# Two context stages of a decoder: buffers, store order and instruction order

## The chip, the core and the metric

The kernel runs on one core of a Trainium2 chip. The metric is the device time of one execution in microseconds (us). Each of the core's engines has its own instruction queue, worked off in order: TensorE (PE; its weight loads are listed as PEld), VectorE (DVE), ScalarE (ACT), GpSimd (POOL) and SyncE (SP), which issues all transfers here. Engines wait for each other on semaphores.

## What is computed

The reference is a two-layer decoder on x (16 batches of 256 rows of 128) with a context ctx_768 (16 batches of 1601 rows of 96). Each layer has a self-attention part, a cross attention over the context and a mixture of experts. What matters here are the keys and values of the two cross attentions:

```python
k = (key_value @ Wk + bk).reshape(B, Nkv, H, D).transpose(0, 2, 1, 3)
v = (key_value @ Wv + bv).reshape(B, Nkv, H, D).transpose(0, 2, 1, 3)
attn = jnp.einsum('bhqd,bhkd->bhqk', q, k) * scale
```

with Nkv = 1601, H = 16 heads and D = 8.

## The kernel before

The kernel is a chain of stages with a barrier of all engines between them. `cross` runs once a layer: a norm, the query projection, `context_stage`, then `cross_attention`, which reads the keys and values from memory. So `context_stage` runs twice, under the names c0k and c1k, over the 16 batches n of the context. It splits the 1601 rows into 13 tiles of 128 (the last has 65) and these into four quads q of 4, 4, 4 and 1 tiles. For a batch it does this:

- SP loads the context rows into `cin` (L452 and L455; 1536 rows and 65).
- TensorE transposes the tiles of a quad into PSUM `tp` (L495); ScalarE copies the quad into `cT` (L522).
- TensorE projects a quad's keys into `kp` (L503) and its values into `vp` (L509). DVE adds the bias and writes keys to `full` (L563) and values to `vt` (L567).
- The keys, 128 x 1601 in f32, become three bf16 parts whose sum has the precision of f32: ScalarE rounds `full` to the high part (L530); GpSimd subtracts it into `rest` (L476); ScalarE rounds `rest` to the middle part (L533); GpSimd subtracts again, into `full` (L479); ScalarE rounds that to the low part (L536).
- SP stores the three parts to `k_ctx` (L442) and the values to `v_ctx` (L445).

`cin`, `cT`, `full`, `rest`, `parts` and `vt` have two buffers each, `tp`, `kp` and `vp` two banks each. Every engine's program is written by `over_pairs`: batches 0 and 1 and the last two as straight code, a loop over pairs between. The order on each queue is the order of the code: ScalarE takes copy (n+1, q) and a part of batch n in turn; TensorE takes all transposes of a batch, then all its projections; SP takes the load of batch n, the key store of n-2, its value store. DVE begins batch n when the low part of n-2 is there and the value store of n-2 has landed.

## Time and profile before

| what | us |
|---|---|
| median of 3 runs (lowest, highest) | 7086.99 (7079.01, 7087.08) |
| span of the profiled execution | 7062.9 |
| stage c0k, first issue to the next stage's first instruction | 244.2 |
| stage c1k, the same | 239.4 |

The profile is of one execution; its span goes from the first instruction to the last and leaves out what lies around it in the device time, 24.1 us against the median. In a row of the time order of instructions stand the start, the duration, the engine, the line, the operation, what it writes and reads, and in brackets how long the engine stood idle before it and for whom. The granted clock (PEclk) is a share of TensorE's 2.4 GHz; 0.50 is 1.2 GHz.

### The profile page before, as it was taken

The page shows a single profiled execution, that of the slowest core. Times are in us where ns is not written, and L with a number is a line of the kernel's source. Part 1 is how long each engine was busy: PE and PEld are TensorE (multiplying, and loading weights), DVE is VectorE, ACT ScalarE, POOL GpSimd, SP SyncE. Part 2 cuts the span into 40 slices and gives each one's busy share as a digit, 9 for nine tenths or more (in the row PEclk, how much of TensorE's full clock was granted, in tenths as well). Part 3 has the DMA queues.
Part 4 walks back from the last instruction along what each step waited for, and adds up shares of the span by engine and source line. Part 5 has one row for each costly group of instructions (what it writes and reads, how often), then busy time and mean ns, then how long its engine had stood idle before and what let it go on. Part 6 is the DMA issues. An engine that isn't in the chain of part 4 may idle for free. (4 is left out here: it accounts for less than half of the span.)

```text
span 7062.9 us, 139442 instructions
## 1 busy us (share of the span) xinstructions
PE 5536.5 (78%) x46679; PEld 2990.7 (42%) x46679; DVE 4746.6 (67%) x8810; ACT 3148.0 (45%) x4716; POOL 2122.0 (30%) x2723
## 2 busy tenths in 40 slices
PE   3686647688888865978498999996567699999759
PEld 2343425222222232434256888885525233333234
DVE  5464663699999954456656777763453699999644
ACT  0233424467767741223433444442214477777522
POOL 0101324467767740003026555542204100000000
PEclk6898978799999977989796888876778799999879
DMA  2220015322222210002243434331115322222200
GB/s 61 47 48 10 7 27 182 107 56 57 58 57 59 57 43 19 0 0 100 104 138 111 120 111 122 110 100 60 49 30 191 100 62 66 64 64 66 56 12 12
DMA packets 747531, 484.44 MB, mean 69 GB/s; under 512 B 516504, under 2 KB 682240, under 8 KB 741568
## 3 DMA queue, kind: packets, MB, share of 16 engines
q1 hardware_dynamic: 747200, 480.04, 24.0%
q8 instruction: 205, 3.36, 0.2%
q14 instruction: 126, 1.03, 0.0%
HBM read 282.34 MB, written 196.37 MB: 68 GB/s over the span
## 5 line engine op out<-in xcount | busy, mean ns | idle before, releaser
L1481 ACT ACTIVATE c0a_raised<-c0a_sb 128x1024 f32<-128x1024 f32 (+1 forms) x832 | 836.5, 1025 | 321.7 <-PE c0a_sb L1293 317.4
L1246 POOL TENSOR_SCALAR c0a_prob<-c0a_raised 128x1024 f32<-128x1024 f32 (+1 forms) x832 | 864.7, 1039 | 382.3 <-ACT c0a_raised L1481 349.2
L1481 ACT ACTIVATE c1a_prob<-c1a_sb 128x1024 f32<-128x1024 f32 (+1 forms) x832 | 828.5, 1029 | 204.5 <-PE c1a_sb L1293 200.7
L1369 DVE TENSOR_REDUCE c0a_pmax<-c0a_sa 128x2 f32<-128x802 f32 (+1 forms) x704 | 697.1, 990 | 68.9 <-PE c0a_sa L1261 64.6
L1369 DVE TENSOR_REDUCE c1a_pmax<-c1a_sa 128x2 f32<-128x802 f32 (+1 forms) x704 | 698.3, 992 | 66.2 <-PE c1a_sa L1261 62.1
L1261 PE MATMUL c0a_sa<-c0a_K,c0a_Q 48*128 48x401 bf16 (+1 forms) x2048 | 475.1, 351 | 188.2 <-DVE c0a_pmax L1369 104.5
L1261 PE MATMUL c1a_sa<-c1a_K,c1a_Q 48*128 48x401 bf16 (+1 forms) x2048 | 465.5, 345 | 104.5 <-DVE c1a_pmax L1369 49.6
L1312 PE MATMUL c0a_pv<-c0a_prob,c0a_V 128*9 128x256 f32 x6656 | 530.9, 390 | 4.7 <-POOL c0a_prob L1246 4.1
L1312 PE MATMUL c1a_pv<-c1a_prob,c1a_V 128*9 128x256 f32 x6656 | 518.0, 382 | 0.7 <-issue 0.5
L1261 PEld LDWEIGHTS c0a_sa<-c0a_K,c0a_Q 48*128 48x128 bf16 x2048 | 130.0, 94 | 678.3 <-DVE c0a_pmax L1369 335.1
L2997 PE MATMUL dd_lb<-dd_src 64*128 64x128 f32 (+1 forms) x3584 | 360.4, 348 | 37.7 <-POOL dd_src L2980 15.2
L1293 PE MATMUL c0a_sb<-c0a_Q,c0a_K 51*128 51x256 bf16 (+1 forms) x3328 | 380.0, 277 | 0.8 <-ACT c0a_raised L1481 0.8
L3188 DVE COPY_PREDICATED dd_AB<-dd_keys_mask,dd_lb 128x512 f32<-128x512 int32 x320 | 287.7, 958 | 138.0 <-PE dd_lb L2997 128.0
L1293 PE MATMUL c1a_sb<-c1a_Q,c1a_K 51*128 51x256 bf16 (+1 forms) x3328 | 375.9, 272 | 0.9 <-ACT c1a_prob L1481 0.9
L1374 DVE TENSOR_REDUCE c0a_pmax<-c0a_sa 128x1 f32<-128x401 f32 (+1 forms) x640 | 361.5, 565 | 12.3 <-PE c0a_sa L1261 10.1
L1374 DVE TENSOR_REDUCE c1a_pmax<-c1a_sa 128x1 f32<-128x401 f32 (+1 forms) x640 | 362.7, 567 | 5.1 <-PE c1a_sa L1261 2.0
L1261 PEld LDWEIGHTS c1a_sa<-c1a_K,c1a_Q 48*128 48x128 bf16 x2048 | 127.5, 93 | 555.2 <-DVE c1a_pmax L1369 278.1
L1537 POOL TENSOR_TENSOR c1o_yn<-c1o_y,c1o_r 128x256 f32<-128x256 f32 x8 | 6.3, 806 | 1144.9 <-DMA c1o_r<-y_scale 1144.9
L2961 POOL TENSOR_TENSOR dd_src<-dd_src,dd_total 128x128 f32<-128x128 f32 x512 | 219.0, 449 | 400.0 <-PE dd_lb L2997 399.9
L2997 PEld LDWEIGHTS dd_lb<-dd_src 64*128 64x128 f32 (+1 forms) x3584 | 294.2, 231 | 78.0 <-issue 27.4
L930 DVE TENSOR_REDUCE s_pmax<-s_sa 128x2 f32<-128x512 f32 x256 | 170.4, 687 | 124.1 <-PE s_sa L822 121.9
L1075 ACT ACTIVATE s_prob<-s_sb 128x1024 f32<-128x1024 f32 x128 | 131.0, 1024 | 250.0 <-PE s_sb L847 250.0
(608 smaller groups left out, 11310.3 us busy)
## 6 DMA issues: line engine op xcount, KB each, us to landing
dd_src<-unit_in SPq DMA_DIRECT2D x32, 1024.0 KB, 7.8
k_ctx<-c0k_parts SPq DMA_DIRECT2D x16, 1200.8 KB, 4.7
c0a_K<-k_ctx SPq DMA_DIRECT2D x128, 150.1 KB
k_ctx<-c1k_parts SPq DMA_DIRECT2D x16, 1200.8 KB, 4.7
c1a_K<-k_ctx SPq DMA_DIRECT2D x128, 150.1 KB
unit_in<-ds_raw SPq DMA_DIRECT2D x32, 512.0 KB, 2.6
unit_v<-ds_vs SPq DMA_DIRECT2D x32, 512.0 KB, 2.6
unit_in<-dp_res SPq DMA_DIRECT2D x32, 512.0 KB, 2.9
```

The source lines that it names most:

```text
L930: dve.tensor_reduce(pmax[:, u, 2 * h + tiles[0]:2 * h + tiles[0] + m, k:k + 1] .rearrange("p m a -> p (m a)"), sa[:, i % 2, 0:m * (b - a)] ...
L1075: act.activation(dst[0:r, c0(u, c), :, :], sb_[0:r, c0(u, c), :, :], ACT.Exp).then_inc(b_exp, 1)
L1246: pool.tensor_scalar(prob[0:r, in_ring(v, c), :, :, :], raised[0:r, in_ring(v, c), :, :, :], 1.0, math.exp(-FLOOR), ALU.min, ALU.max).then ...
L1261: return pe.matmul(tile[:, 0:b - a], Q[at, v, pr, s * P:(s + 1) * P], K[at, v, pr, a:b], start=True, stop=True)
L1293: ins = pe.matmul(sb_[0:r, in_both(v, c), e, pr, :], K[at, v, pr, c * P:c * P + r], Q[at, v, pr, :], start=True, stop=True)
L1312: ins = pe.matmul(pv[x * 32:x * 32 + V9, 0, :], V[0:r, v, c, x, :], prob[0:r, in_ring(v, c), x // 2, x % 2, :], start=(c == 0), stop=(c == ...
L1369: dve.tensor_reduce(pmax[:, u, :, 2 * pr + s, k], sa2[:, :, 0:w], AX.X, ALU.max).then_inc(a_reduced, 1)
L1374: dve.tensor_reduce(pmax[:, u, x % 2, 2 * pr + s, k:k + 1], sa1[:, 0:w], AX.X, ALU.max).then_inc(a_reduced, 1)
L1481: act.activation(dst[0:r, in_ring(v, c), :, :, :], sb_[0:r, in_both(v, c), :, :, :], ACT.Exp).then_inc(b_exp, 1)
L2961: pool.tensor_tensor(kq[:, x], kq[:, x], tot[:, :, 0].unsqueeze(2).to_broadcast([P, nb, c]), ALU.mult)
L2997: ins = pe.matmul(lb[u][0:keys, h, :, s * 64:(s + 1) * 64] .rearrange("p a (b i) -> p a b i", i=1 << v), src[rows, n % 3, 3, u, s * P:s * ...
L3188: dve.copy_predicated(out[:, :, :, 1, :], mask.unsqueeze(1).to_broadcast([P, 4, P // c, c]), lb[u][:, :, :, 0:P].rearrange("p h a (b i) -> ...
```

## The change

Only `context_stage` changes. All engines' programs are written out for the 16 batches, with no loops. `parts` and `vt` have three buffers. SP issues the first load ahead of the weights, then, for each batch n, the load of n+2, the value store of n, and the key store of n-1. GpSimd's second subtraction writes the low bf16 part itself, and ScalarE's rounding of it falls away. ScalarE takes the copies of batch n in pairs between the high and the middle part of n-2. TensorE alternates the projection of a quad of batch n with the transposes of the same quad of n+1. The new SP, GpSimd and ScalarE programs, and the parts of the others that change:

```diff
+    DEPTH = 3
-        parts = st.sb("parts", [P, 2, 3, LC], BF16)
-        vt = st.sb("vt", [P, 2, KT, H, HD + 1])
+        parts = st.sb("parts", [P, DEPTH, 3, LC], BF16)
+        vt = st.sb("vt", [P, DEPTH, KT, H, HD + 1])
...
+                def load(n):
+                    u = n % 2
+                    if n >= 2:
+                        sp.wait_ge(turned, (n - 1) * NQ)
...
+                def store_values(n):
+                    sp.wait_ge(v_biased, (n + 1) * NQ)
+                    sp.dma_start(v_dst[n], vt[:, n % DEPTH, :, :, :].rearrange("p k h c -> p k (h c)")
+                                 ).then_inc(v_stored[n % DEPTH], 16)
+
+                def store_keys(n):
+                    sp.wait_ge(lo_ready, n + 1)
+                    sp.dma_start(k_dst[n].rearrange("c p t -> p c t"), parts[:, n % DEPTH, :, :]
+                                 ).then_inc(k_stored[n % DEPTH], 16)
+
+                load(0)
                 sp.dma_start(wk_in[:, :], wk).then_inc(loaded, 16)
...
-                over_pairs(sp, B, unit)
-                store(B - 2, 0)
-                store(B - 1, 1)
...
+                load(1)
+                for n in range(B):
+                    if n + 2 < B:
+                        load(n + 2)
+                    store_values(n)
+                    if n >= 1:
+                        store_keys(n - 1)
+                store_keys(B - 1)
...
+                def last_part(n):
                     pool.wait_ge(mid_ready, n + 1)
-                    pool.tensor_tensor(full[:, u, :], rest[:, u, :], parts[:, u, 1, :],
-                                       ALU.subtract).then_inc(rest2_ready, 1)
-                over_pairs(pool, B, unit)
+                    pool.tensor_tensor(parts[:, n % DEPTH, 2, :], rest[:, n % 2, :], parts[:, n % DEPTH, 1, :],
+                                       ALU.subtract).then_inc(lo_ready, 1)
+
+                for n in range(B):
+                    first_rest(n)
+                    last_part(n)
...
+                def turn(n, q):
+                    t0, count = QUADS[q]
+                    if q == 0:
+                        pe.wait_ge(cin_loaded[n % 2], (n // 2 + 1) * 32)
+                    if n * NQ + q >= 2:
+                        pe.wait_ge(cT_ready, n * NQ + q - 1)
...
+                for q in range(NQ):
+                    turn(0, q)
                 pe.wait_ge(loaded, 64)
                 pe.wait_ge(w_sorted, 1)
...
+                for n in range(B):
+                    for q in range(NQ):
+                        project(n, q)
+                        if n + 1 < B:
+                            turn(n + 1, q)
...
-                    else:
-                        act.wait_ge(rest2_ready, n + 1)
-                        act.activation(parts[:, u, 2, :], full[:, u, :], ACT.Copy).then_inc(lo_ready, 1)
...
                 for q in range(NQ):
-                    turn(0, 0, q)
-                over_pairs(act, B, unit)
+                    copy_turned(0, q)
+                for n in range(1, B):
+                    if n >= 2:
+                        high(n - 2)
+                    copy_turned(n, 0)
+                    copy_turned(n, 1)
+                    if n >= 2:
+                        middle(n - 2)
+                    copy_turned(n, 2)
+                    copy_turned(n, 3)
+                high(B - 2)
+                middle(B - 2)
+                high(B - 1)
+                middle(B - 1)
...
-                    if not early(n, 2):
-                        dve.wait_ge(lo_ready, n - 1)
-                        dve.wait_ge(v_stored[u], j * 16)
+                for n in range(B):
+                    u = n % 2
+                    if n < DEPTH:
+                        dve.wait_ge(vt_set, n + 1)
+                    else:
+                        dve.wait_ge(v_stored[n % DEPTH], 16 * (n // DEPTH))
+                    if n >= 2:
+                        dve.wait_ge(rest_ready, n - 1)
```

The waits in `copy_turned`, `high`, `middle` and `project` are those of the functions that they replace, with three key buffers in `high`; `first_rest` waits for the middle part of the batch before last where it waited for the second subtraction.

## Rows read from the trace of the kernel before

**Rows 1.** The page's first line.
```profile
span 7062.9 us, 139442 instructions
```

**Rows 2.** Time order of instructions at the ends of c0k and c1k.
```profile
1051.73 0.35 SPq L434 DMA_DIRECT2D c0k_wk_in<-in_L_xattn_Wk_dram  x1
...
1053.83 0.43 SPq L452 DMA_DIRECT2D c0k_cin<-in_ctx_dram  x1
...
1287.38 0.48 SPq L445 DMA_DIRECT2D v_ctx<-c0k_vt  x1
1295.91 10.96 POOL L1238 MEMSET c0a_K<- 128x3202 bf16 x4 [10.55 <-POOLq L62]
...
5281.32 0.35 SPq L434 DMA_DIRECT2D c1k_wk_in<-in_L_xattn_Wk_dram  x1
...
5520.76 10.96 POOL L1238 MEMSET c1a_K<- 128x3202 bf16 x4 [10.58 <-POOLq L62]
```

**Rows 3.** The parts' tile: duration min/median/max in ns, first and last start.
```profile
L476 POOL TENSOR_TENSOR c0k_rest<-c0k_full,c0k_parts x16: 3018/3118/3225, 1074.8 to 1277.5; 128x1601 f32<-128x1601 f32 x16
...
L479 POOL TENSOR_TENSOR c0k_full<-c0k_rest,c0k_parts x16: 3021/3128/3254, 1079.7 to 1282.1; 128x1601 f32<-128x1601 f32 x16
...
L476 POOL TENSOR_TENSOR c1k_rest<-c1k_full,c1k_parts x16: 3021/3119/3225, 5302.7 to 5502.3; 128x1601 f32<-128x1601 f32 x16
```

**Rows 4.** Time order of instructions in one period of c0k.
```profile
1195.13 1.53 ACT L530 ACTIVATE c0k_parts<-c0k_full 128x1601 bf16<-128x1601 f32 x1
...
1196.73 3.02 POOL L476 TENSOR_TENSOR c0k_rest<-c0k_full,c0k_parts 128x1601 f32<-128x1601 f32 x1 [5.23 <-ACT c0k_parts L530]
...
1199.79 1.54 ACT L533 ACTIVATE c0k_parts<-c0k_rest 128x1601 bf16<-128x1601 f32 x1 [2.65 <-POOL c0k_rest L476]
...
1201.40 3.24 POOL L479 TENSOR_TENSOR c0k_full<-c0k_rest,c0k_parts 128x1601 f32<-128x1601 f32 x1 [1.65 <-ACT c0k_parts L533]
...
1204.68 1.54 ACT L536 ACTIVATE c0k_parts<-c0k_full 128x1601 bf16<-128x1601 f32 x1 [2.88 <-POOL c0k_full L479]
...
1206.38 0.69 PE L503 MATMUL c0k_kp<-c0k_cT,c0k_wk 96*128 96x65 f32 x2 [2.35 <-ACT c0k_cT L522]
...
1208.88 1.53 ACT L530 ACTIVATE c0k_parts<-c0k_full 128x1601 bf16<-128x1601 f32 x1
```

**Rows 5.** Groups by line, 1040 to 1310: busy us, mean ns, idle before.
```profile
L563 DVE TENSOR_SCALAR c0k_full<-c0k_kp,c0k_bk 128x512 f32<-128x512 f32 x48 | 35.9, 748 | 110.6 <-DMA v_ctx<-c0k_vt 89.6 <-PE c0k_kp L503 21.0
L567 DVE TENSOR_TENSOR c0k_vt<-c0k_vp,c0k_bv 128x512 f32<-128x512 f32 x48 | 32.9, 685 | 5.6 <-PE c0k_vp L509 3.6
...
L522 ACT ACTIVATE c0k_cT<-c0k_tp 96x512 f32<-96x512 f32 x48 | 28.0, 583 | 93.7 <-PE c0k_tp L495 93.7
```

**Rows 6.** Windows: busy PE, PEld, DVE, ACT, POOL; granted clock, DMA share, GB/s.
```profile
1136.00:1138.00 2.00, 0.00 (x0) 0.00 (x0) 0.79 (x2) 1.65 (x2) 0.29 (x1) 1.00 0.00 0
1138.00:1140.00 2.00, 1.97 (x10) 1.89 (x11) 0.57 (x2) 0.00 (x0) 0.00 (x0) 0.52 0.52 202
...
1180.00:1194.00 14.00, 13.18 (x51) 9.28 (x49) 4.32 (x8) 6.17 (x7) 6.24 (x2) 0.55 0.61 200
1194.00:1207.00 13.00, 8.13 (x48) 5.84 (x47) 4.75 (x9) 6.17 (x7) 6.26 (x2) 0.98 0.66 216
...
1197.20:1198.20 1.00, 1.00 (x3) 0.55 (x4) 0.00 (x0) 0.00 (x0) 1.00 (x1) 1.00 1.15 468
```

**Rows 7.** Transfers by issue: KB each, median us from issue to landing.
```profile
k_ctx<-c0k_parts SPq DMA_DIRECT2D x16, 1200.8 KB, 4.7
...
v_ctx<-c0k_vt SPq DMA_DIRECT2D x16, 936.0 KB, 7.1
```

**Rows 8.** The queue from 1112 to 1180: packets, MB, share of 16 engines.
```profile
q1 hardware_dynamic: 10870, 14.02, 63.1%
```

**Rows 9.** GpSimd's groups, whole span: fills in bf16 and f32, mean ns.
```profile
L1238 POOL MEMSET c0a_K<- 128x3202 bf16 x4 | 11.0, 2784 | 10.5 <-POOLq L62 10.5
...
L469 POOL MEMSET c0k_vt<- 128x3744 f32 x1 | 3.2, 3217 | 61.8 <-POOLq L62 61.8
```

More of the change, by code:

```diff
@@ L409, in context_stage @@
         w_sorted = st.sem("w_sorted")
+        vt_set = st.sem("vt_set")
         cin_loaded = [st.sem("cin_loaded0"), st.sem("cin_loaded1")]
@@ L467, in _ @@
+                store_keys(B - 1)
+                for i in range(DEPTH):
+                    sp.wait_ge(k_stored[i], 16 * len(range(i, B, DEPTH)))
+                    sp.wait_ge(v_stored[i], 16 * len(range(i, B, DEPTH)))
             @block.gpsimd
             def _(pool):
-                pool.memset(vt[:, :, :, :, :], 1.0).then_inc(vt_set, 1)
-                def unit(n, u, j):
+                for i in range(DEPTH):
+                    pool.memset(vt[:, i, :, :, :], 1.0).then_inc(vt_set, 1)
@@ L483, in _ @@
             @block.tensor
             def _(pe):
+                def turn(n, q):
[4 more added lines that the diff above has]
+                        pe.wait_ge(cT_ready, n * NQ + q - 1)
+                    for t in range(t0, t0 + count):
+                        rows = P if t < KT - 1 else TAIL
+                        ins = pe.transpose(tp[0:DC, q % 2, (t - t0) * P:(t - t0) * P + rows],
+                                           cin[0:rows, n % 2, t, :], ident[0:rows, 0:rows])
+                    ins.then_inc(turned, 1)
@@ new lines, in project @@
+                def project(n, q):
+                    u = n % 2
+                    t0, count = QUADS[q]
+                    a, b = keys_of(q)
+                    pe.wait_ge(cT_ready, n * NQ + q + 1)
+                    if n * NQ + q >= 2:
+                        pe.wait_ge(k_biased, n * NQ + q - 1)
+                    pe.matmul(kp[:, q % 2, 0:b - a], wk_sb[:, :], cT[:, u, a:b], start=True, stop=True
+                              ).then_inc(k_projected, 1)
+                    if n * NQ + q >= 2:
+                        pe.wait_ge(v_biased, n * NQ + q - 1)
+                    for t in range(t0, t0 + count):
+                        rows = P if t < KT - 1 else TAIL
+                        ins = pe.matmul(vp[0:rows, q % 2, (t - t0) * P:(t - t0 + 1) * P],
+                                        cT[:, u, t * P:t * P + rows], wv_sb[:, :], start=True, stop=True)
+                    ins.then_inc(v_projected, 1)
@@ L538, in unit @@
-                def unit(n, u, j):
-                    for q in range(max(NQ, 3)):
-                        if q < NQ and not (isinstance(n, int) and n == B - 1):
-                            turn(n + 1, 1 - u, q)
-                        if q < 3:
-                            split(n, u, j, q)
-                for q in range(NQ):
-                    turn(0, 0, q)
-                over_pairs(act, B, unit)
+                    act.activation(cT[:, n % 2, a:b], tp[0:DC, q % 2, 0:b - a], ACT.Copy).then_inc(cT_ready, 1)
@@ new lines, in high, with middle @@
+                def high(n):
+                    act.wait_ge(k_biased, (n + 1) * NQ)
+                    if n >= DEPTH:
+                        act.wait_ge(k_stored[n % DEPTH], 16 * (n // DEPTH))
+                    act.activation(parts[:, n % DEPTH, 0, :], full[:, n % 2, :], ACT.Copy).then_inc(hi_ready, 1)
+                def middle(n):
+                    act.wait_ge(rest_ready, n + 1)
+                    act.activation(parts[:, n % DEPTH, 1, :], rest[:, n % 2, :], ACT.Copy).then_inc(mid_ready, 1)
```

86 lines of the change are left out of this document (15 added, 71 removed).

## The prediction

> **What bounds the kernel now.** I went from the page to one stage. Only the two context stages change (c0k and c1k, 16 batches each), so I first looked up their ends in the time order of instructions: c0k runs from its first load issue at 1051.73 us to the first instruction of the next stage at 1295.91, c1k from 5281.32 to 5520.76 [rows 2]. That is 244.2 and 239.4 us of a span of 7062.9 [rows 1]; no engine works across these borders, so what a stage saves is saved in the whole.
>
> The view of the key parts' tile gives the pace inside: the first subtraction on GpSimd (L476) starts at 1074.8 in batch 0 and at 1277.5 in batch 15 [rows 3]. I call its start in batch n S(n) and the distance of two of them the period: 202.7 / 15 = 13.51 us, in c1k 199.6 / 15 = 13.31; 13.41 on the mean. The time order of one period [rows 4] shows why. It is a ring, not an engine: high part on ScalarE, subtraction on GpSimd, middle part on ScalarE, second subtraction, low part (1204.68 to 1206.2), and only behind the low part in ScalarE's queue the last context copy, for which TensorE has idled 2.35 us. TensorE then turns the next batch's first tiles, ScalarE copies them, and the next high part starts (1208.88). In this ring every step waits for the one before it. Beside it DVE waits 89.6 us in sum for value stores [rows 5], because SP puts the value store of a batch behind its key store, which waits for the low part; with two buffers that comes back as a late DVE.
>
> What the resources need for a batch without the ring's waits is the floor for anything faster:
> - GpSimd: 3.12 + 3.13 = 6.25 us of work [rows 3], but the second subtraction also waits 1.65 us for ScalarE's middle part [rows 4].
> - ScalarE: three parts at 1.53 to 1.54 [rows 4], three copies at 0.58 [rows 5] and a short one, some 6.6 us.
> - DVE: 3 x (0.75 + 0.69) [rows 5] and two short ones, under 5 us.
> - TensorE: 8.1 us busy in a period at granted clock 0.98 (the 2.4 GHz level), 13.2 us at 0.55 (nearly all of it at 1.2 GHz) [rows 6].
> - Transfers: a batch moves 1200.8 KB of keys, 936.0 KB of values [rows 7] and 1601 x 96 x 4 bytes of context, 2.80 MB. In 68 us the queue moved 14.02 MB, five batches, at a share of 63.1% [rows 8]: 0.631 x 68 / 5 = 8.6 us a batch.
>
> **The change, part by part.**
>
> *Low part written by GpSimd.* It takes away one ScalarE instruction (1.54 us) and its place in the ring: 16 a stage. The subtraction now writes bf16. No subtraction in the trace does. The nearest rows are GpSimd's fills: 2784 ns for 3202 bf16 elements, 3217 ns for 3744 in f32 [rows 9], 0.87 and 0.86 ns an element, so the type written makes no difference that shows. I take 3.13 us, and as its ends the spread of the subtractions themselves, 3.02 and 3.25 [rows 3], 0.1 us a period to either side.
>
> *ScalarE's order, unrolled.* Now high(n-2), copies (n,0) and (n,1), middle(n-2), copies (n,2) and (n,3). The middle part finds ScalarE free as long as two copies (1.2 us) fit beside the first subtraction (3.12). Behind the second subtraction lie two copies (0.8) and the next high part (1.53) with 3.13 to spare. So high(n+1) is ready before GpSimd is, and GpSimd's own cycle is 3.12 + 1.65 + 3.13 + 0.05 = 7.95 us. High waits for the last key bias of its batch; queued behind that wait are the copies and through them TensorE. DVE finishes a batch while GpSimd works on an earlier one, so it is not late at 5 us of work in 8.
>
> *TensorE's order.* Projections of batch n alternate with the transposes of n+1. The same instructions, 8.1 us at the full level. The new exposure: a late context load now stops not only transposes but the projections queued behind them.
>
> *Three buffers, value store first.* DVE's wait for a value store now looks three batches back, over 20 us at any pace here, against 7.1 us of landing [rows 7]; the 89.6 us go. On SP the value store waits for the last value bias, with the key store of the batch before and then a load queued behind it; the bias of batch n is done several us before last_part(n-1), so nothing is held. The store also names its rows as 13 runs of 576 bytes a partition, no longer one of 7488. The context load is already cut in 384-byte runs and is part of the 8.6 us, so I bound this at nothing to one more context load's worth of time, 0.61 / 2.80 x 8.6 = 1.9 us a batch, and take nothing, since the bytes stay.
>
> *The load's route.* The key store of batch n-1 goes out at S(n), the load of n+3 right behind. The key store lands 4.7 us after its issue [rows 7], the load some 1.9 us later, at S(n) + 6.6. From there to S(n+2): one quad of projections with its transposes (512 of 1601 columns of 8.1 us, 2.6) and four transposes more (0.5), a copy 0.58, the middle part with its handoffs 1.65, the second subtraction 3.13; in all 15.1 us for two periods, 7.6 each. Not the bound, but only 1.8 us from it at 8.5.
>
> So three cycles lie close together: GpSimd 7.95, TensorE 8.1, transfers 8.6. Engine shares above 1 do occur (1.15 in one microsecond, at 468 GB/s [rows 6]), so packets overlap a little and 8.6 is slightly too much; I take **8.5 us a period**, with the transfers continuous. By the best microsecond, 468 GB/s, the batch's bytes need only 6.0, and GpSimd would be the bound.
>
> The Trainium skill ("DMA: Bandwidth & Descriptors", section Specifications) gives about 358 GB/s of HBM for a core. By that a batch needs an estimated 7.8 us, less than GpSimd's cycle, and the first rival below would be the outcome; the measured mean of 2.80 MB in 8.6 us is 326 GB/s, so this trace puts transfers slower than the page.
>
> *Ends of a stage.* Tail: now S(15) = 1277.5 to 1295.91, 18.4 us. After: 7.9 for the subtractions and middle part, 0.1, the key store's 4.7, and the 1.4 between the last landing (1287.38 + 7.1) and the next stage [rows 2, 7]: 14.1, a gain of 4.3. Head: the load goes out ahead of the weights, 2.1 us sooner (1051.73 instead of 1053.83 [rows 2]), but the weights follow behind it and the first high part now stands behind all four copies of batch 1. Between nothing and 2.1; I take 1. Unrolling: the first and last two batches were straight code before and keep the same chain; nothing.
>
> **Sum.** Periods: 15 x (13.51 - 8.5) = 75.1 and 15 x (13.31 - 8.5) = 72.1; tails 8.6; heads 2. Together 158 us. The stages become some 164 and 162 us. The span goes from 7062.9 to 6905; the median of the runs, 7086.99, lies 24.1 above the span, which stays: **6929 us**.
>
> **The rivals.** For each period p the time is 7087 - 30 x (13.41 - p) - 10.6.
> - *GpSimd paces*, transfers overlap better than their share says: p = 7.95 to 8.2, 6913 to 6920. For it: the 468 GB/s; against: the share's own mean over five batches [rows 8].
> - *Transfers with gaps, or the load late*: SP issues in order and each wait there can leave the queue empty; the 1.9 us for small runs belongs here too. p = 9 to 10.2, 6944 to 6980. For it: the route's small reserve.
> - *The clock swings.* TensorE stood still from 1136 to 1138 at granted clock 1.00, and the next 2 us were granted 0.52 [rows 6]; the falls now follow the wait for the copy behind the low part, which goes. But if the new short waits for copies and PSUM keep half of each batch at 1.2 GHz, TensorE's (8.1 + 13.2) / 2 = 10.7 is the period: 6995. The Trainium skill ("TensorE: Matmul & The Clock Gate", section A second HAM failure mode: psum-queue depth-cycling) describes such swings from frequent micro-idles between groups. Here TensorE is to be busy 8.1 of 8.5 us, so I give it little.
> - *Slower: TensorE stays at 1.2 GHz.* A nearly all-slow window of 14 us held 13.2 us of TensorE work; with the interleaved waits p = 14 to 14.7, 7094 to 7115. It decides from p = 13.8 on. Against it: the period right behind that window was granted 0.98 [rows 6], with TensorE busy only 8.1 of 13 us.
> - *The change doesn't do what it says*: another order on ScalarE or SP keeps one ring over everything, p near 13.4: only the ends gain, 7076.
>
> **How the numbers follow.** Forecast 0.55, GpSimd paces 0.17, gaps or late load 0.14, swinging clock 0.10, no change 0.02, slow clock 0.02. A difference under about 0.2% (14 us) can't be told from no change. Faster holds the first four, 0.96; same 0.02; slower 0.02. The range runs from 6903 (p = 7.95 and the heads' and tails' full gain, with a few us of spread in the runs) to 6985 (gaps at their worst); it leaves out the swinging clock and the last two, 0.14.
>
> **What would show it.** Right: S(n) every 8.5 us; GpSimd's idle before the second subtraction still 1.65 and before the first under 1; DVE's wait for value stores gone; transfer share near 1 through the stage; granted clock near 1.00 after the head. TensorE's longest wait should name the context load. Wrong: a transfer share of 0.9 or less with GpSimd back to back (first rival), SP or the load named as releaser with a share under 0.9 (second), clock under 0.9 in the stage (third and fourth), a second subtraction far from 3.1 us.

## The result and the profile after

| | us |
|---|---|
| kernel before, median of 4 runs (lowest, highest) | 7083.0 (7054.7, 7087.1) |
| changed kernel, median of 4 runs (lowest, highest) | 6881.6 (6877.7, 6895.3) |
| ratio, 95% interval | 0.9725 (0.9707 to 0.9743) |
| span of the profiled execution, before and after | 7062.9 and 6880.8 |

Faster, by 201 us of the medians against a forecast of 158, and 47.4 us below the predicted time. Of all executions reported here one, at 7486.5 us, was in a slower state and is left out. The page of the changed kernel (its first line, then two queues with packets, MB and share of 16 engines) shows the same packets on the transfer queue as before, 747200, so the value store's 13 runs a partition did not change their number:

```profile
span 6880.8 us, 138736 instructions
...
q1 hardware_dynamic: 747200, 480.04, 24.5%
q8 instruction: 194, 3.18, 0.2%
```

The ends of the two stages, from the time order of the changed kernel (they answer to [rows 2]):

```profile
1050.72 0.38 SPq L439 DMA_DIRECT2D c0k_cin<-in_ctx_dram  x1
...
1217.71 2.77 POOL L1261 MEMSET c0a_K<- 128x3202 bf16 x1 [7.06 <-POOLq L62]
...
5177.60 0.38 SPq L439 DMA_DIRECT2D c1k_cin<-in_ctx_dram  x1
...
5335.58 2.77 POOL L1261 MEMSET c1a_K<- 128x3202 bf16 x1 [7.00 <-POOLq L62]
```

So c0k went from 244.2 to 167.0 us and c1k from 239.4 to 158.0. From stage end to stage end the two profiles differ like this:

| stretch | before | after | difference |
|---|---|---|---|
| up to c0k | 1051.7 | 1050.7 | -1.0 |
| c0k | 244.2 | 167.0 | -77.2 |
| c0k's end to c1k | 3985.4 | 3959.9 | -25.5 |
| c1k | 239.4 | 158.0 | -81.5 |
| c1k's end to the end | 1542.1 | 1545.2 | +3.1 |

The two context stages give 158.7 us, the forecast's 158. Another 23.4 us come from stages that the change doesn't touch (20.7 between the repeated profiles below).

Inside, the view of GpSimd's tile (c0k's answer, then c1k's; it answers to [rows 3]) gives the period, first to last start of L482 by 15: 8.80 us in c0k, 8.21 in c1k.

```profile
L482 POOL TENSOR_TENSOR c0k_rest<-c0k_full,c0k_parts x16: 3009/3122/3257, 1070.5 to 1202.5; 128x1601 f32<-128x1601 f32 x16
L487 POOL TENSOR_TENSOR c0k_parts<-c0k_rest,c0k_parts x16: 3022/3233/3255, 1075.4 to 1207.4; 128x1601 bf16<-128x1601 f32 x16
its engine sat idle before it (us, times) until:
  ACT c0k_parts L553: 39.9, 16
  ACT c0k_parts L549: 15.0, 1
...
L482 POOL TENSOR_TENSOR c1k_rest<-c1k_full,c1k_parts x16: 3013/3123/3262, 5197.4 to 5320.5; 128x1601 f32<-128x1601 f32 x16
...
  ACT c1k_parts L553: 31.0, 16
```

The idle lines decide who paces. The first subtraction waits for the high part (L549) once, for the first batch; from there GpSimd is either at work or waiting for ScalarE's middle part (L553): 39.9 us in 16 batches where 16 x 1.65 = 26.4 are the handoff's own. So it isn't the transfers that hold the next batch back directly; the surplus of 13.5 us in c0k and 4.6 in c1k is a late middle part. The time order of the longest case, 6.00 us at 1148.96, shows what makes it late:

```profile
1132.15 0.39 SPq L450 DMA_DIRECT2D k_ctx<-c0k_parts  x1
...
1133.18 3.34 SPq L441 DMA_DIRECT2D c0k_cin<-in_ctx_dram  x1
...
1141.48 1.09 PE L504 MATMUL c0k_tp<-ident,c0k_cin 128*96 128x128 f32 x4 [3.00 <-DMA c0k_cin<-in_ctx_dram]
1142.36 1.91 PE L515 MATMUL c0k_kp<-c0k_cT,c0k_wk 96*128 96x512 f32 x2
1142.66 0.59 ACT L543 ACTIVATE c0k_cT<-c0k_tp 96x512 f32<-96x512 f32 x1 [3.97 <-PE c0k_tp L504]
...
1146.87 0.59 ACT L543 ACTIVATE c0k_cT<-c0k_tp 96x512 f32<-96x512 f32 x1 [3.62 <-PE c0k_tp L504]
1147.36 1.53 ACT L553 ACTIVATE c0k_parts<-c0k_rest 128x1601 bf16<-128x1601 f32 x1
...
1148.96 3.25 POOL L487 TENSOR_TENSOR c0k_parts<-c0k_rest,c0k_parts 128x1601 bf16<-128x1601 f32 x1 [6.00 <-ACT c0k_parts L553]
```

The load is issued behind the key store, its last part at 1133.18, and TensorE can start on it 8.3 us later, at 1141.48. TensorE has then waited 3.00 us for it and runs at half clock; ScalarE's two copies (L543) come late, and the middle part (L553) stands behind them in its queue. Windows of the same kernel (busy PE, PEld, DVE, ACT, POOL, then granted clock, transfer share, GB/s) show the clock, and that c1k, at 1.00 throughout, has little of this:

```profile
1136.00:1140.00 4.00, 2.48 (x18) 1.81 (x15) 2.38 (x5) 2.69 (x4) 3.25 (x2) 1.00 1.08 329
1140.00:1146.00 6.00, 4.52 (x16) 3.44 (x17) 0.75 (x1) 0.59 (x1) 2.97 (x1) 0.50 1.00 343
...
1130.00:1160.00 30.00, 25.44 (x151) 19.87 (x149) 15.71 (x26) 15.55 (x19) 20.70 (x7) 0.89 0.88 294
...
5230.00:5260.00 30.00, 27.32 (x179) 21.47 (x180) 17.34 (x30) 17.36 (x22) 21.76 (x8) 1.00 1.01 334
```

### The profile page after: what moved, and what is told of

Same layout as the page of the kernel before. It is cut to its first block and busy times, and to the rows that moved or that the text cites. A ratio compares the mean times of both kernels' runs of the same rounds, so it can differ in the third digit from the quotient of the medians.

```text
span 6880.8 us, 138736 instructions
## 1 busy us (share of the span) xinstructions
PE 5450.3 (79%) x46679; PEld 2943.8 (43%) x46679; DVE 4755.6 (69%) x8810; ACT 3102.1 (45%) x4684; POOL 2124.6 (31%) x2727
## 3 DMA queue, kind: packets, MB, share of 16 engines
q1 hardware_dynamic: 747200, 480.04, 24.5%
q14 instruction: 130, 1.06, 0.0%
## 5 line engine op out<-in xcount | busy, mean ns | idle before, releaser
L2250 DVE TENSOR_TENSOR f0e_hu<-f0e_sg,f0e_up 128x512 f32<-128x512 f32 x136 | 93.6, 688 | 221.0 <-PE f0e_up L2203 216.1
```

The lines of the kernel that those rows point to most:

```text
L2250: dve.tensor_tensor(hu[:, s % 2, :], sg[:, s % 2, :], up[:, s % 2, :], ALU.mult).then_inc(hu_ready, 1)
```

## Experiments on the time outside the two stages

Two theories stood at first: that the time in unchanged stages comes with the layout of the code, or that it is chance between executions. Four kernels ran together.

**The kernel before and the changed one again** (no edit).

> The kernel before, unchanged, for a second trace. Theory 1 (position of code): TensorE's two stalls of 5.4 us in the first cross attention, each with program transfers running, are tied to where its code lies, so they come back at the same two places (units 11 and 31), and the distance from the end of c0k to the start of c1k is again within 4 us of 3985. Theory 2 (chance): they lie elsewhere or are missing and the distance moves by 10 us or more. Both context stages again 244 and 239 us, within 3.

> The changed kernel again, for a second trace. c1k at 158 us within 2. c0k lost some 9 us to stretches at granted clock 0.50 that follow TensorE's waits of 2 to 3 us for the context load: if these are chance (the phase of load and clock), c0k comes out anywhere from 158 to 168; if they are tied to the stage, 167 within 2. Time within 15 us of 6882.

Before: 7072.4 us beside a median of 7061.9 (13 runs, 7050.4 to 7080.2), with stages of 243.4 and 243.3 us. It has two stalls again, as in the first profile, but at other times and so in other batches (1500.1 and 1582.7 us, against 1576.8 and 1959.2), and 3989.7 us from c0k's end to c1k. So neither theory came true whole: the number of stalls and the distance stayed nearly the same, the batches did not.

After: 6891.9, c0k 163.5 us and c1k 163.7, periods 8.81 and 8.71. The forecast of 158 for c1k missed. The two stages sum to 327.2 us, 325.0 in the first profile.

**The loops of the context stages written out in the kernel before**, on all five engines alike (`written_out` calls `unit(n, n % 2, n // 2)` for each n):

```diff
-                over_pairs(pe, B, unit)
+                written_out(pe, B, unit)
```

> The kernel before with the loops of the context stages written out, and nothing else: order, buffers and the low part stay. Both context stages stay at 244 and 239 us, within 3, by every theory of mine, since the ring is untouched. Theory 1 (position of code): TensorE's program is 674 instructions longer, exactly as in the changed kernel, so the stages behind move as they did there: the distance from the end of c0k to the start of c1k falls from 3985 to about 3960, and the time falls by some 25 to 40 us. Theory 2 (chance per execution): time within 10 us of before.

7045.0 us, ratio 0.9973 (0.9960 to 0.9985): 17 us faster, with periods of 13.35 and 13.31 us, as before. So writing out gains little inside the stages (239.8 and 239.6 us; 243.4 and 243.3 in the repeat of before, 244.2 and 239.4 in the first profile) and more outside: c0k's end to c1k takes 3965.1 us instead of 3985.4 and 3989.7. That is near the 3960 of the first theory, but its 25 to 40 us of the whole were too many.

**Waits already met behind TensorE's last matmul of each context stage** of the kernel before; with them TensorE's program has as many instructions as the written-out one:

```diff
                 over_pairs(pe, B, unit)
+                for _ in range(675):
+                    pe.wait_ge(loaded, 64)
```

> The kernel before with 675 waits on a semaphore that is long set, on TensorE behind its last work in each context stage (337 instructions a stage after building), where it idles for some 18 us anyway. TensorE's program gets as long as in the changed kernel; the context stages' work is the same. Theory 1 (position of code): the first cross attention loses one or both of its 5.4 us stalls and the distance from c0k's end to c1k's start falls by 10 to 25 us. Theory 2 (chance): within 5 us of 3985. Context stages within 4 us of 244 and 239.

7145.4 us, ratio 1.0115 (1.0092 to 1.0138): slower by 84 us, which I had not foreseen (the profiled execution by 69 and 76, against the two of before). The waits lengthen each stage by 14 to 18 us. Nearly all the rest is in the first cross attention, c0a: there TensorE stood still 13 times, before the same weight load in 13 of the 16 batches. The kernel before stands still before this weight load in two batches. Here is one, first the row in the time order of its TensorE weight loads, then the windows around it:

```profile
1576.79 0.11 PEld L1261 LDWEIGHTS c0a_sa<-c0a_K,c0a_Q 48*128 48x128 bf16 x2 [5.42 <-issue]
```
```profile
1571.00:1576.00 5.00, 0.88 (x11) 0.20 (x9) 1.37 (x2) 1.02 (x1) 1.97 (x2) 0.90 0.05 7
1577.00:1585.00 8.00, 8.00 (x59) 2.18 (x59) 6.25 (x12) 4.26 (x5) 3.12 (x3) 0.50 0.28 76
```

TensorE waited 5.42 us for nothing that the profile names ("issue"), all engines came to rest behind it, and the next 8 us ran at granted clock 0.50. Only instruction packets (q8) moved in that gap, two of them. Three more kernels were to find which engine's code it is.

**In the kernel before TensorE's loops alone written out, and the other four engines' alone; the changed kernel with the waits, and the changed kernel a third time.** The edits are those above, on the engines named; for the first:

```diff
-                over_pairs(pe, B, unit)
+                written_out(pe, B, unit)
```

> Kernel before, with only TensorE's loops of the two context stages written out; all other engines keep theirs. Theory P (TensorE's own code, as it lies and as it was run through, decides how often its instruction loads stop it in the first cross attention, c0a): as with all loops written out, no stall in c0a, c0a 1240 to 1243 us instead of some 1260, kernel 12 to 22 us faster than before. Rival (the other engines' code or its share of the loads decides): two or so stalls as before, c0a 1255 to 1263, kernel within 6 us of before.

> The reverse: kernel before, with the loops of the context stages written out on SP, GpSimd, ScalarE and DVE, and TensorE's kept. Theory P: TensorE's code lies as before, two or so stalls of some 5 us in c0a, c0a 1255 to 1263 us, kernel within 6 us of before. Rival: no stalls, c0a 1240 to 1243, kernel 12 to 22 us faster.

> Changed kernel with 675 waits already met (337 instructions) behind TensorE's last matmul of each context stage, which moves all of TensorE's later code. In the kernel before the same waits cost 14 to 18 us in each context stage by themselves and brought 13 stalls and 35 us into c0a. Theory P, in its strong form that a move by this much brings stalls: c0a has stalls again and takes 1255 to 1300 us. Its weak form, that some positions are free of them and the written-out code stays so: no stalls, c0a 1241 to 1244. In both the context stages come out 14 to 18 us longer than 158 to 167, from the waits themselves.

> The changed kernel again, timed beside the three above. Expected as in its first timing, ratio 0.970 to 0.974 to the kernel before, context stages 158 to 167 us, first cross attention 1242 to 1244 us with no stall. It also gives the distance of the kernel with loops written out to the changed one on one chip.

TensorE's alone: 7044.6 us, 0.9973 (0.9961 to 0.9985), the whole gain of the written-out kernel. The others' alone: 7068.2, 1.0007 (0.9992 to 1.0023), no gain. The changed kernel with waits: 7032.1, against 6873.4 (0.9733, 0.9706 to 0.9760) without. The distance from c0a's first fill to the start of its last value matmul shows what the stalls cost there. The rows of these two tiles for TensorE's loops alone, for the others' alone, and for the changed kernel with waits:

```profile
L1244 POOL MEMSET c0a_K<- x4: 2762/2766/2840, 1288.2 to 1296.4; 128x3202 bf16 x4
L1318 PE MATMUL c0a_pv<-c0a_prob,c0a_V x6656: 376/379/634, 1338.8 to 2532.4; 128*9 128x256 f32 x180, 65*9 65x256 f32 x16
```
```profile
L1244 POOL MEMSET c0a_K<- x4: 2762/2764/2847, 1297.6 to 1305.8; 128x3202 bf16 x4
L1318 PE MATMUL c0a_pv<-c0a_prob,c0a_V x6656: 376/383/634, 1347.8 to 2573.5; 128*9 128x256 f32 x180, 65*9 65x256 f32 x16
```
```profile
L1263 POOL MEMSET c0a_K<- x4: 2761/2767/2841, 1236.4 to 1244.6; 128x3202 bf16 x4
L1337 PE MATMUL c0a_pv<-c0a_prob,c0a_V x6656: 376/383/634, 1286.7 to 2531.6; 128*9 128x256 f32 x180, 65*9 65x256 f32 x16
```

| kernel | TensorE's loops | stalls in c0a | c0a, us | q8 packets |
|---|---|---|---|---|
| before; again | kept | 2; 2 | 1258.3; 1261.8 | 205; 205 |
| others' loops written out | kept | 5 | 1275.9 | 232 |
| before, with waits | kept | 13 | 1297.3 | 306 |
| all written out | written out | 0 | 1239.8 | 194 |
| TensorE's written out | written out | 0 | 1244.2 | 194 |
| changed; again; third | written out | 0; 0; 0 | 1242.7; 1241.8; 1239.9 | 194; 194; 194 |
| changed, with waits | written out | 13 (7 more in c1a) | 1295.2 | 377 |

The packets are those of q8 on each page. The strong form came true: stalls, instruction packets and the length of c0a go together in all ten profiles, and the ten variants of the changed kernel further down, which keep its written-out loops, have 0 stalls, 194 packets and 1239.7 to 1245.0 us. With the others' loops written out more stalls came than forecast (5 and 1275.9 us; two or so and 1255 to 1263 were expected).

One thing ties the stalls in c0a together: in all five profiles that have them they stand before the same weight load, the 66th of a batch's 756. What differs is how many batches they hit, and in the two profiles of the kernel before also which (counted from 0, batches 3 and 8, then 2 and 3). So the place is fixed, and with loops kept chance has a part in which batches stall.

The cause is TensorE's own code: written out, no stalls, whatever the other engines do. But it isn't the writing out as such, since the waits bring the stalls back. Nor is it only how many TensorE instructions stand ahead of c0a: the waits were counted so that the kernel before has as many as the written-out ones, and it has 13 stalls where they have none. What makes one layout bad was not found. The Trainium skill ("Runtime: NRT & Kernel Launch", section Instruction fetch mechanics) says that a taken branch to code outside the fetched window costs a fetch before execution goes on. The runs agree that instruction packets move in a stall; but all ten profiles are of the same loop in c0a, so this alone doesn't tell 0 stalls from 13.

It also bears on the spread. With TensorE's loops kept, 12 runs lay between 7049.8 and 7091.8; with them written out, 12 runs on the same chip between 7039.1 and 7049.5. (The ten runs with all loops written out, on another chip, lay between 7036.4 and 7061.7, so the narrow band is not the rule.) At 6 to 8 us a stall (31.7 / 5; 15.6 / 2) a few more or fewer would make the wider spread; only profiled executions show stalls, so this much is argued.

## Experiments on the period

The three profiles of the changed kernel hold six context stages. In three of them the granted clock stays at 1.00 until the last batches (c1k of the first profile, both of the third) and the periods are 8.21, 8.30 and 8.23 us; in the other three it is 0.83 to 0.94 over 30 us for most of the stage, and they are 8.80, 8.81 and 8.71. So the clock's falls behind late loads go with some 0.5 us of the period, and which stages have them changes from execution to execution. Windows of c1k in the second profile and of c0k in the third:

```profile
5230.00:5260.00 30.00, 23.81 (x125) 18.19 (x124) 12.40 (x20) 13.18 (x18) 18.47 (x6) 0.83 0.91 299
1130.00:1160.00 30.00, 25.72 (x169) 20.10 (x168) 16.80 (x28) 15.89 (x20) 23.38 (x8) 1.00 0.99 333
```

Theory T is the prediction's: transfers, at 8.5 us a batch. Theory G: GpSimd's cycle, with its wait for the middle part, and a load that comes too late. All of these change the changed kernel.

**GpSimd's first subtraction one batch ahead:**

```diff
+                first_rest(0)
                 for n in range(B):
-                    first_rest(n)
+                    if n + 1 < B:
+                        first_rest(n + 1)
                     last_part(n)
```

> Changed kernel, but GpSimd takes the first subtraction of batch n+1 ahead of the second one of batch n, so that ScalarE's middle part (1.65 us with its handoffs) lies beside GpSimd's work and GpSimd's own cycle is 6.3 us instead of 8.0. In the changed kernel the first subtraction never waited after batch 0, and the second one waited 39.9 us (c0k) and 31.0 us (c1k) for the middle part. Theory G (GpSimd's cycle with its wait for the middle part paces the stage): the period falls from 8.8/8.2 us to what comes next, TensorE's 7.1 us or a little above, 7.1 to 7.7, stages 142 to 151 us, the kernel 20 to 40 us faster than the changed one. Theory T (the transfers pace it, as predicted at 8.5 us): the period stays 8.2 to 8.8, the idle time only moves from the second to the first subtraction, stages 158 to 167.

6975.6 us, ratio 0.9868 (0.9849 to 0.9886): 94 us slower than the changed kernel's first timing, neither theory. The view of GpSimd's tile in c0k gives the period, 163.3 / 15 = 10.89 us (c1k 11.17), that of the transposes' tile the wait behind it:

```profile
L482 POOL TENSOR_TENSOR c0k_rest<-c0k_full,c0k_parts x16: 3017/3120/3261, 1071.3 to 1234.6; 128x1601 f32<-128x1601 f32 x16
...
  ACT c0k_parts L551: 84.5, 15
```
```profile
  DMA c0k_cin<-in_ctx_dram: 119.2, 14
```

The high part is now late because TensorE is, and TensorE waits for the context (119.2 us in both of its parts, matmuls and weight loads, where the changed kernel has 60.2). SP issues the load behind the key store, and that store behind the second subtraction, which now comes one first subtraction later. This is the prediction's "load's route", as a ring that paces.

**No context loads after batch 1**, alone and with the edit above:

```diff
                 for n in range(B):
-                    if n + 2 < B:
-                        load(n + 2)
                     store_values(n)
...
-                        pe.wait_ge(cin_loaded[n % 2], (n // 2 + 1) * 32)
+                        pe.wait_ge(cin_loaded[n % 2], 32)
```

> Changed kernel without the context loads of batches 2 to 15 (batches 0 and 1 are used again, so 0.61 of 2.76 MB a batch is left out, and every later result differs). TensorE can't wait for a load any more and the queue carries 22% less. Both theories: the second subtraction waits 1.65 us only, granted clock 1.00 in both stages, period at GpSimd's 8.0 us, stages 154 to 156 us. If the period stays at 8.2 to 8.8, neither the loads nor the queue made it longer, and ScalarE's or TensorE's order did. Transfer share of the stage about 0.78.

> Both edits: no context loads after batch 1, and GpSimd's first subtraction one batch ahead. Theory T: now that the queue has 22% less to carry the earlier subtraction pays, period 7.1 to 7.3 us (TensorE) here although it stayed at 8.2 to 8.8 with the loads. Theory G: the same 7.1 to 7.7 with and without the loads.

The later batches then compute on the context of the first two. Alone: periods 7.91 and 7.91, the second subtraction's wait 26.4 us = 16 x 1.65, share about 0.70, whole 6868.8 us (median of three).

```profile
L480 POOL TENSOR_TENSOR c0k_rest<-c0k_full,c0k_parts x16: 3017/3132/3263, 1074.9 to 1193.5; 128x1601 f32<-128x1601 f32 x16
...
  ACT c0k_parts L551: 26.4, 16
```

With both: 7.03 and 7.03, whole 6840.5. A window of the second shows TensorE as the bound, never idle:

```profile
1110.00:1140.00 30.00, 30.00 (x200) 23.76 (x199) 20.09 (x35) 19.86 (x26) 26.56 (x9) 1.00 0.77 309
```

So GpSimd's cycle is 7.91 us, TensorE's 7.03, not 8.1. But the load's lateness and its bytes went together here.

**Three context buffers**, each load issued one batch earlier, all bytes kept:

```diff
-        cin = st.sb("cin", [P, 2, KT, DC])
+        cin = st.sb("cin", [P, 3, KT, DC])
...
-                    u = n % 2
-                    if n >= 2:
-                        sp.wait_ge(turned, (n - 1) * NQ)
+                    u = n % 3
+                    if n >= 3:
+                        sp.wait_ge(turned, (n - 2) * NQ)
...
```

> Changed kernel with three buffers for the context instead of two, each load issued one batch earlier. In the changed kernel TensorE waited 29.0 us (c0k) and 26.6 us (c1k) for the context. Theory G, loads late because their buffer comes free late: the waits fall to that of the first batch (14 us), granted clock 1.00 in both stages, the second subtraction waits 1.65 us, period 7.95 to 8.1, stages 154 to 157. Theory T, loads late because the queue is full: the waits stay, or move to ScalarE's wait for the key store, period 8.2 to 8.8, stages 158 to 167.

6863.4 us (6861.7 to 6864.3), ratio 0.9709 (0.9690 to 0.9727). GpSimd's tile, the transposes' tile, both in c0k, and a window:

```profile
L483 POOL TENSOR_TENSOR c0k_rest<-c0k_full,c0k_parts x16: 3012/3130/3264, 1070.3 to 1188.8; 128x1601 f32<-128x1601 f32 x16
...
  ACT c0k_parts L554: 26.4, 16
```
```profile
  DMA c0k_cin<-in_ctx_dram: 28.7, 2
```
```profile
1100.00:1130.00 30.00, 27.92 (x182) 21.68 (x182) 17.88 (x31) 17.07 (x22) 23.70 (x8) 1.00 1.05 358
```

7.90 us in both stages with the same 2.80 MB a batch, only the first batch's wait for the context left, clock 1.00 until the last batches, stages 150.8 and 151.8 us. Theory T falls: the transfers carry a batch in 7.90 us when asked early enough. Theory G holds.

**Three context buffers with GpSimd ahead, the same with longer runs in the load** (a partition takes 12 rows that lie together; keys and values permuted alike), **and the longer runs alone:**

```diff
-                    sp.dma_start(cin[:, u, 0:KT - 1, :], ctx_in[n, 0:whole, :].rearrange("(k p) d -> p k d", p=P)
+                    sp.dma_start(cin[:, u, 0:KT - 1, :], ctx_in[n, 0:whole, :].rearrange("(p k) d -> p k d", p=P)
```

> Changed kernel with three context buffers and GpSimd's first subtraction one batch ahead of the second. Alone the second edit made the period 10.9 us, because the load stands in SP's queue behind the key store, which it made later; with no loads it went to 7.0 us, TensorE's own. Theory now (GpSimd's cycle paces as long as the load is early; nothing else is near): the period goes from 7.9 (three buffers alone) to 7.0 to 7.2, stages 138 to 142 us, kernel 6838 to 6845 us. Rival, the transfers stop it on the way: 2.80 MB in 7.9 us is 355 GB/s, and 7.0 us would need 399; if the queue gives no more than 355 to 370, the period stays at 7.6 to 7.9, stages 147 to 152, kernel 6852 to 6864.

> Three context buffers, GpSimd's first subtraction one batch ahead, and the context loaded so that a partition takes 12 rows that lie together (one run of 4608 bytes instead of 12 of 384); keys and values are permuted alike, which the attention doesn't see. Without the last edit the period was 7.66 and 7.71 us with the transfer share at 1.01 to 1.06, 365 GB/s. Theory: the short runs of the load carry more time than their bytes, so the transfers get under TensorE's 7.03 us: period 7.0 to 7.2, stages 138 to 142 us, kernel 6838 to 6848 us, transfer share under 1. Rival: it is the bytes that count, 2.80 MB at some 365 GB/s: period stays at 7.6 to 7.7, kernel 6855 to 6862.

> Changed kernel with that load alone: two context buffers, GpSimd in the changed kernel's order, runs of 4608 bytes instead of 384. Theory: a load of some 1600 short runs is slow on its way, not only late; with 193 runs it lands sooner, TensorE's waits for the context fall from 29.0 and 26.6 us to near that of the first batch (14 us), and the period to GpSimd's 7.9, as with three buffers: stages 151 to 154 us, kernel 6860 to 6866. Rival: the load is late because it is issued late and stands behind 1.2 MB of keys; run length changes little: period 8.2 to 8.8, stages 156 to 167, kernel 6868 to 6882.

| edits to the changed kernel | period c0k, c1k | stages | median | ratio to before |
|---|---|---|---|---|
| three context buffers | 7.90, 7.90 | 150.8, 151.8 | 6863.4 | 0.9709 (0.9690 to 0.9727) |
| and GpSimd ahead | 7.66, 7.71 | 149.4, 150.3 | 6859.1 | 0.9698 (0.9683 to 0.9714) |
| and long runs | 7.37, 7.39 | 147.2, 148.2 | 6859.1 | 0.9702 (0.9688 to 0.9715) |
| long runs alone | 8.00, 7.90 | 150.8, 152.5 | 6866.5 | 0.9717 (0.9702 to 0.9732) |

Here at last the transfers seem to pace: with GpSimd ahead TensorE could do 7.03, but it waits for the context again (matmuls of the second kernel 5.6 us between 1110 and 1180, of the third 2.6), and the queue's share is near 1.00 or over it. Whether all of that wait is the bytes, or some of it still the order of issue, was not separated. Windows of the second and the third:

```profile
1150.00:1180.00 30.00, 27.99 (x181) 21.56 (x179) 18.27 (x31) 17.87 (x25) 24.76 (x9) 1.00 1.06 364
```
```profile
1120.00:1150.00 30.00, 28.31 (x186) 22.16 (x185) 18.45 (x33) 19.05 (x24) 25.39 (x10) 1.00 1.00 373
```

For the second row the rival came true, 2.80 MB / 7.68 us = 365 GB/s. For the third both were half right: the short runs cost some 0.3 us a batch (7.68 to 7.38), but TensorE's 7.03 was not reached at 2.80 MB / 7.38 us = 380 GB/s, and the whole gained nothing that can be measured over the second. Long runs alone do what a third context buffer does, as forecast, with one line. The two stages together take 302.6, 299.7, 295.4 and 303.3 us in these four, against 325.0, 327.2 and 314.7 in the three profiles of the changed kernel: 11 to 32 us less. In the ratios to before, the intervals of the changed kernel (0.9725, 0.9707 to 0.9743; 0.9733, 0.9706 to 0.9760) overlap with these, so in the whole the gain over it is likely, not settled.

## Experiments on the other parts

**Last part rounded by ScalarE again**, behind the last copy of the batch; GpSimd and DVE wait accordingly:

```diff
-                    pool.tensor_tensor(parts[:, n % DEPTH, 2, :], rest[:, n % 2, :], parts[:, n % DEPTH, 1, :],
-                                       ALU.subtract).then_inc(lo_ready, 1)
+                    pool.tensor_tensor(full[:, n % 2, :], rest[:, n % 2, :], parts[:, n % DEPTH, 1, :],
+                                       ALU.subtract).then_inc(rest2_ready, 1)
...
                     copy_turned(n, 3)
+                    if n >= 2:
+                        low(n - 2)
...
```

> Changed kernel with one part undone: the last part is rounded by ScalarE again, behind the last context copy of the batch, and GpSimd's second subtraction writes f32. Theory of the ring: low part and next high part then both stand on ScalarE between the second subtraction and the next first one, so the period is 3.12 + 1.65 + 3.13 + some 1.6 + some 1.6 = 11.1 us, stages some 203 us, kernel some 80 us slower than the changed one. Rival: ScalarE has the time (8.1 us of work), the low part fits beside the rest, period 8.2 to 8.8, kernel within 15 us of the changed one.

6965.4 us, 0.9855 (0.9835 to 0.9876); periods 11.01 and 11.01, 11.1 expected. The time order of one period is the ring of [rows 4] again, without the copy in it:

```profile
1137.54 3.24 POOL L483 TENSOR_TENSOR c0k_rest<-c0k_full,c0k_parts 128x1601 f32<-128x1601 f32 x1 [3.08 <-ACT c0k_parts L550]
...
1142.43 3.02 POOL L488 TENSOR_TENSOR c0k_full<-c0k_rest,c0k_parts 128x1601 f32<-128x1601 f32 x1 [1.65 <-ACT c0k_parts L554]
1145.48 1.54 ACT L558 ACTIVATE c0k_parts<-c0k_full 128x1601 bf16<-128x1601 f32 x1 [2.54 <-POOL c0k_full L488]
1146.92 1.52 ACT L550 ACTIVATE c0k_parts<-c0k_full 128x1601 bf16<-128x1601 f32 x1
...
1148.52 3.02 POOL L483 TENSOR_TENSOR c0k_rest<-c0k_full,c0k_parts 128x1601 f32<-128x1601 f32 x1 [3.08 <-ACT c0k_parts L550]
```

Of the parts undone singly this one weighs most: some 84 us against the changed kernel's first timing. The order on TensorE and on ScalarE and the earlier first load were not undone singly, so how the rest of the stages' 158.7 us divides among them is open.

**Two buffers for parts and values instead of three** (`DEPTH = 2`):

> Changed kernel with two buffers for the parts and the values instead of three. Theory: the high part of batch n then waits for the key store of n-2, issued just after the first subtraction of n-1 begins and landing 6 us later; with the high part's 1.5 us the first subtraction of n can start 7.7 us after that of n-1, inside the period of 8.2 to 8.8, so next to nothing changes: kernel 0 to 10 us slower than the changed one. Rival: the third buffer carries the gain, the wait for a store paces the stage, period 9.5 us or more, kernel 35 us or more slower, with the high part or DVE waiting for a store's landing.

6895.4 us, 0.9748 (0.9728 to 0.9768), periods 8.80 and 8.52. That is 14 and 22 us above the two medians of the changed kernel, 6881.6 and 6873.4, and 3 above its repeat of 6891.9; the intervals of the ratios overlap. So, near the forecast of 0 to 10 us, little or nothing: the wait of a high part for a key store came to 6 us in a stage.

**Key store ahead of the value store:**

```diff
-                    store_values(n)
                     if n >= 1:
                         store_keys(n - 1)
+                    store_values(n)
```

> Changed kernel with the key store of the batch before ahead of the value store again, as in the kernel before. Theory: with three buffers nobody waits for a value store, and the load behind both is issued at the later of the two anyway, so nothing: kernel within 10 us of the changed one, period 8.2 to 8.8. Rival: the value store now goes out together with the key store, the load lands behind both, and TensorE waits for it longer: period 9 to 10 us, kernel 10 to 40 us slower, more TensorE wait for the context than 29.0 and 26.6 us.

6923.0 us, 0.9790 (0.9771 to 0.9809): 41 us slower, periods 9.79 and 9.68. My theory was wrong, the rival right: the value store now goes out just behind the key store and ahead of the load, and in c0k the second subtraction waits 54.8 us for the middle part (39.9 in the changed kernel).

## Why the prediction was right or wrong

The time came out 47.4 us below the forecast for two steps of the sum that lie outside the two stages, the last two points here. Inside the stages the forecast number was met, but by a step that was wrong, the first point.

- **The period, 8.5 us: right in size by luck, wrong in cause.** Measured 8.80 and 8.21, mean 8.5. 15 x (13.51 - 8.80) + 15 x (13.31 - 8.21) = 147.2 us, and the ends 11.5, where 147.2 and 10.6 stood. But it came from "transfers 8.6 us a batch", and the queue carried a batch in 7.66 to 7.71 (three context buffers with GpSimd ahead), 7.37 with longer runs. The failed step is the queue's share times the time by five batches [rows 8], taken as a floor: at 63.1% it gave 2.80 MB in 8.6 us, 326 GB/s, and the same bytes went at 364 in the window above. What paces is the first rival, GpSimd at 7.90 (named at 7.95 to 8.2), plus a part of the second, the late load. Two causes happened to sum to the third, and the size itself moved between 8.2 and 8.8 with the clock. The signs that the prediction named could not show this: c1k had a share of 0.97 to 1.05, clock 1.00, DVE's wait for value stores gone and the context load as TensorE's longest wait, all as forecast, and only the edits told the causes apart.
- **The load's route: the step that was mis-sized.** "Lands at S(n) + 6.6" was 9.3 at the case shown (1132.15 to 1141.48), and 7.9 to 9.4 for the eight loads that TensorE waited for in c0k behind the first; the key store now shares the queue with a value store and takes 6.1 us instead of 4.7. Put into the same sum the case shown gives (15.1 + 2.7) / 2 = 8.9 us, the eight loads 8.2 to 9.0: by this estimate the route bounds the period, where the prediction had left it 1.8 us to spare. Taking the load out of it (third context buffer, 7.90) or lengthening it (GpSimd ahead, 10.89; key store first, 9.79) moved the period as it says.
- **GpSimd's bf16 subtraction:** 3.13 with 0.1 to either side; measured 3.23.
- **TensorE's 8.1 us a batch** was too much; at full clock it is 7.03. Of the difference some 0.6 us are the last matmuls of the window read, which ran at the lower level: the projections of the short quad took 0.69 and 0.63 us there, 0.33 and 0.38 in the changed kernel at granted clock 1.00. The rest is not traced.
- **The clock:** the swinging rival was partly there in c0k (0.83 to 0.94 over 30 us until 1190), behind the waits for the late load, and went with some 0.5 us of the period; with three context buffers the granted clock is 1.00 until the last batches. The Trainium skill ("TensorE: Matmul & The Clock Gate", section A second HAM failure mode: psum-queue depth-cycling) describes, for another kernel, swings from frequent micro-idles between groups; with three context buffers TensorE is busy 27.92 of 30 us, with short waits between, and no swing shows.
- **Heads and tails:** heads gained 3.3 and 1.6 (1 each forecast), tails 3.2 and 3.4 (4.3 each). Of the 1.1 us missing in c0k's tail 0.75 are the step from the last landing to the next stage: it took 2.15 us, before and after, and 1.4 had come out because the last value store was given the median landing of 7.1 us where it had 6.4.
- **"Unrolling: nothing", and "what a stage saves is saved in the whole": wrong by 23.4 us.** Writing out TensorE's loops took the stalls out of c0a, 15.6 us here; with that edit alone c0a had none either, and the whole kernel was 18 us faster. The other 8 us lie in small amounts in several stages and are not traced.
- **"24.1 above the span, which stays": wrong by 23.3 us.** The changed kernel's median lies 0.8 above its profiled span. An execution's time lies some 2 us above its own span (7072.4 and 7070.3 in the repeat); the other 22 must be the distance between two executions of the kernel before (the profiled one's own time is not on record), which ran from 7042 to 7087 on the chips of this study, with medians of 7062 to 7070 on the later ones. Together with 0.7 from the stages, these make the 47.4 us of the miss.

## What to carry to other kernels

When a queue's share is near 1, ask of each transfer when it is issued and what it stands behind, before taking the share as a bound: here the smallest transfer of the three, asked for late and behind 1.2 MB, held up everything else. Whoever makes an engine earlier should follow what else is issued behind its result; here a subtraction moved forward cost some 94 us through a load. And a change of code size can move stages that it doesn't touch: compare their lengths and their stalls for "issue" before explaining a gain by the edit, and set a forecast against the profiled execution's own time.

## What the runs showed of the hardware

- TensorE stood still for 3.4 to 5.4 us at a time in a loop of a later stage, waiting for nothing that the profile names, while instruction packets moved; in the case shown the granted clock was 0.50 for the next 8 us. Some 340 more TensorE instructions in each of two earlier stages, with nothing to do, made the changed kernel 159 us slower. Of the 147 us between the two profiled executions 43 lie in the two context stages (36 of them in the tails, where the waits stand), 55 in c0a and 45 in c1a.
- With runs of 4608 bytes in the load, the queue moved 373 GB/s over 30 us at a share of 1.00; with 384-byte runs a share of 1.06 went with 364. So here the higher share was no sign of more throughput. The Trainium skill ("DMA: Bandwidth & Descriptors", section Specifications) gives about 358 GB/s of HBM for a core and 435 as the fabric's ceiling; this one core, with the others idle, lay between them.
